# Negated sparse maximum, GpSimd's bias add and a wait moved, and the load of x ahead of the stores

## The diff under test

VectorE: the window's and the compressed branch's maxima are negated by a product of their own (four numbers a row) right after the compressed maximum is taken, before the last top-64 round. The sparse maximum is negated by the reduction itself, so the product behind it goes.

GpSimd: the bias is added to x before the first two shifts instead of after the third value tile's low part, and in the loop GpSimd waits for VectorE's sparse product before it subtracts the first exponential's high part.

SyncE: the stores of a pair's x2 and normalised x2 are issued after the next load of x, not before it.

```diff
--- before.py
+++ after.py
@@ -570,18 +570,22 @@
             wait_apart(sp, normed_ready, n + 2)
             sp.dma_start(normed_pairs[n], normed2[:]).then_inc(normed_free, 16)
 
-        def body(i, front, back, ahead, early=False):
+        def body(i, front, back, ahead):
+
             if ahead:
                 load_x(i + 1)
+            if back:
+                stores(i - 2)
             if front:
                 load_mask(0, i)
                 load_mask(1, i)
             if ahead:
                 load_context(i + 1)
-            if back:
-                store_x2(1, i - 1)
-                store_x2(0, i - 1)
-                store_normed(i - 1)
+
+        def stores(n):
+            store_x2(1, n)
+            store_x2(0, n)
+            store_normed(n)
 
         sp.dma_start(x_in[:], x_pairs[0]).then_inc(x_loaded, 16)
         weights_of["load_folded"](sp)
@@ -590,15 +594,17 @@
         for b in range(2):
             sp.dma_start(mask[:, b, :], mask_rows[0, b]).then_inc(mask_loaded[b], 16)
         ffn_of["load_weights"](sp)
-        body(0, True, False, True, True)
-        with sp.Fori(1, PAIRS - 1) as i:
+        body(0, True, False, True)
+        body(1, True, False, True)
+        with sp.Fori(2, PAIRS - 1) as i:
             body(i, True, True, True)
         body(PAIRS - 1, True, True, False)
+        stores(PAIRS - 2)
 
         sp.wait_ge(fj_full, fj(PAIRS - 1, FJ - 1))
         sp.wait_ge(normed_free, 16 * (3 * 4 + 1))
         ffn_of["load_first"](sp)
-        body(PAIRS, False, True, False)
+        stores(PAIRS - 1)
         for b in range(2):
             sp.wait_ge(x2_free[b], 16 * (PAIRS + 1))
         sp.wait_ge(normed_free, 16 * (PAIRS + 1))
@@ -702,13 +708,15 @@
                 lo(J_VV0, i)
             if back:
                 exp_lo(7, i - 1)
+            if ahead and front:
+                add_output_bias(i + 1)
             if front:
                 shift(0, i)
                 shift(1, i)
                 lo(J_VV1, i)
-            if ahead and front:
-                add_output_bias(i + 1)
-            if front:
+                if back and ahead:
+
+                    pool.wait_ge(sparse_ready, i + 2)
                 exp_lo(0, i)
                 lo(J_VV2, i)
                 shift(2, i)
@@ -1443,16 +1451,16 @@
                 dve.tensor_reduce(comp_in[:], raw[:].rearrange("p b (g f) -> p b g f", f=GROUP), AX,
                                   ALU.add).then_inc(comp_ready, 1)
                 dve.wait_ge(comp_ready, n + 1)
-                dve.tensor_reduce(maxes[:, :, 2], comp_in[:], AX, ALU.max)
+                dve.tensor_reduce(maxes[:, :, 2], comp_in[:], AX, ALU.max).then_inc(max_ready, 1)
+                dve.wait_ge(max_ready, n + 1)
+                dve.tensor_tensor(neg_maxes[:, :, 0:3:2], maxes[:, :, 0:3:2], keep["negs"][:, :, 0:3:2], ALU.mult)
 
             def sparse(n):
                 dve.wait_ge(top_out, n * 16 + 16)
                 dve.scalar_tensor_tensor(sparse_in[:], left[:], NEG, raw[:], ALU.is_equal,
                                          ALU.mult).then_inc(sparse_ready, 1)
                 dve.wait_ge(sparse_ready, n + 1)
-                dve.tensor_reduce(maxes[:, :, 1], sparse_in[:], AX, ALU.max).then_inc(max_ready, 1)
-                dve.wait_ge(max_ready, n + 1)
-                dve.tensor_tensor(neg_maxes[:], maxes[:], keep["negs"][:], ALU.mult).then_inc(softmax_in, 1)
+                dve.tensor_reduce(neg_maxes[:, :, 1], sparse_in[:], AX, ALU.max, negate=True).then_inc(softmax_in, 1)
 
             def mix(n):
```

## The computation

```python
raw = einsum('bqd,bkd->bqk', Q, K) * scale
w_attn = softmax(where(causal, -inf, raw)) @ V
c_attn = softmax(Q @ Kc.T * scale) @ Vc            # Kc, Vc: means of 4 rows
top_vals, top_idx = top_k(raw, 64)
sparse = zeros_like(raw).at[bi, si, top_idx].set(top_vals)
s_attn = softmax(sparse) @ V
x = x + (((w_attn + c_attn + s_attn) / 3) @ Wo + bo)
...
scores = einsum('bhqd,bhkd->bhqk', qh, kh) + attn_mask      # 16 heads
x = x + merge(softmax(scores) @ vh) @ Wo
...
x = x + qlinear(gelu(qlinear(layernorm(x), w1, b1)), w2, b2)
```

## The kernel as it stood

| what | value |
|---|---|
| time, median of 3 runs (range) | 1654.87 us (1651.92 to 1656.31) |
| the profiled execution's own time, and its span | 1657.15 us, 1655.3 us |
| TensorE busy | 1546.7 us, 93% |
| VectorE busy | 1460.6 us, 88% |
| ScalarE busy | 1216.4 us, 73% |
| GpSimd busy | 1074.7 us, 65% |
| chain that ended last, by engine | PE 40%, DVE 35%, issue 12%, ACT 6%, DMA 3%, POOL 2% |
| the same chain, two of its lines | DVE sparse_in L1450 3%, DMA x_in<-in_x_dram 2% |
| x_in from DRAM | 32 transfers, 256.0 KB each, 2.7 us from issue to landing |
| period of the pipeline (spacing of the same line in the chain) | 42.68 us |

### Profiler output for the unedited kernel

The page is one execution under the profiler, slowest core; times in us unless marked ns, Lnnn a source line. Parts: engine busy times, 40 slices in busy tenths (PEclk is TensorE's granted clock), DMA queues, the critical chain, the costliest instruction groups (busy, mean ns, idle before and its releaser), DMA issues.

```text
span 1655.3 us, 52293 instructions
## 1 busy us (share of the span) xinstructions
PE 1546.7 (93%) x15938; PEld 1228.1 (74%) x15946; DVE 1460.6 (88%) x6188; ACT 1216.4 (73%) x2497; POOL 1074.7 (65%) x1168
## 2 busy tenths in 40 slices
PE   6689999999999999999999999999999999779897
PEld 5568888888888788888888888888888887542465
DVE  4779999999999999999999999999999997669876
ACT  4767777777777777777777777777777776469875
POOL 3467777777777777777777777777777777642000
PEclk9789999999999999999999999999999999889999
DMA  6000000000000000000000000000000000246154
GB/s 213 1 18 29 29 29 29 29 26 24 27 29 29 29 29 29 29 22 23 26 29 26 24 29 29 29 29 29 29 29 29 29 29 17 90 103 151 39 178 166
DMA packets 92292, 74.67 MB, mean 45 GB/s; under 512 B 20832, under 2 KB 91744, under 8 KB 92256
## 3 DMA queue, kind: packets, MB, share of 16 engines
q1 hardware_dynamic: 91296, 74.08, 14.5%
q10 hardware_dynamic: 960, 0.13, 0.1%
HBM read 45.36 MB, written 25.17 MB: 43 GB/s over the span
## 4 chain that ended last, share of the span: by engine, by line
PE 40%; DVE 35%; issue 12%; ACT 6%; DMA 3%; POOL 2%; DVEq 1%; SPq 1%; ACTq 0%; POOLq 0%
PE banks L124 10%; PE banks L127 8%; PE banks L128 8%; DVE scores L1379 6%; DVE tile_max L2118 4%; PE banks L906 3%; DVE sparse_in L1450 3%; DVE heads_t_half L1401 2%; PE banks L926 2%; DVE xn L1334 2%; DMA x_in<-in_x_dram 2%; DVE left L1431 2%; PE banks L798 2%; PE banks L2022 2%; DVE g_t_half L1355 2%
## 5 line engine op out<-in xcount | busy, mean ns | idle before, releaser
L646 POOL TENSOR_TENSOR shifted<-scores,score_max 128x512 f32<-128x512 f32 x256 | 266.8, 1048 | 200.4 <-DVE score_max L1379 195.7
L652 POOL TENSOR_TENSOR exp_t<-exp_copy,exp_t 128x512 f16<-128x512 f32 x256 | 303.9, 1187 | 81.0 <-ACT exp_copy L1168 78.5
L1379 DVE CUSTOM_DVE_ANT_0 scores<-banks,mask 128x128 f32<-128x128 f32 x1024 | 232.7, 285 | 6.5 <-PE banks L906 2.9
L638 POOL TENSOR_TENSOR v_nat<-kv_copy,v_nat 128x512 f16<-128x512 f32 x128 | 149.3, 1167 | 44.4 <-ACT kv_copy L1146 44.4
L1143 ACT ACTIVATE q_t<-banks 128x512 f16<-128x512 f32 x128 | 77.1, 603 | 131.4 <-PE banks L128 131.1
L926 PE MATMUL banks<-ident,shifted 128*128 128x128 f32 x1024 | 153.6, 278 | 10.5 <-ACT exp_copy L1168 6.9
L1166 ACT ACTIVATE exp_t<-banks 128x512 f16<-128x512 f32 x256 | 152.6, 596 | 5.7 <-PE banks L116 2.9
L1168 ACT ACTIVATE exp_copy<-banks 128x512 f32<-128x512 f32 x256 | 155.3, 607 | 0.0
L1146 ACT ACTIVATE kv_copy<-banks 128x512 f32<-128x512 f32 x252 | 149.8, 595 | 0.0
L638 POOL TENSOR_TENSOR k_t<-kv_copy,k_t 128x512 f16<-128x512 f32 x124 | 144.2, 1163 | 0.0
L114 PE MATMUL banks<-v_nat,exp_t 128*128 128x66 f16 x1024 | 121.9, 195 | 7.9 <-POOL exp_t L652 3.2
(11 more groups left out here) (276 smaller groups left out, 5117.4 us busy)
## 6 DMA issues: line engine op xcount, KB each, us to landing
x_in<-in_x_dram SPq DMA_DIRECT2D x32, 256.0 KB, 2.7
ctx_in<-in_ctx_dram SPq DMA_DIRECT2D x32, 256.0 KB, 2.6
x_residual<-x SPq DMA_DIRECT2D x64, 128.0 KB, 1.7
x_normalised<-normed SPq DMA_DIRECT2D x32, 256.0 KB, 2.1
shared<-x_normalised SPq DMA_DIRECT2D x8, 1024.0 KB, 7.0
shared<-x_residual SPq DMA_DIRECT2D x16, 512.0 KB, 3.7
out_dram<-shared SPq DMA_DIRECT2D x16, 512.0 KB, 2.9
mask<-in_fside_Bx1xSxS_dram SPq DMA_DIRECT2D x64, 64.0 KB, 2.0
```

What stands on the lines that cost most here:

```text
L638: pool.tensor_tensor(hilo(dst, *at)[LO], src, hilo(dst, *at)[HI], ALU.subtract).then_inc(kv_split, 1)
L646: pool.tensor_tensor(shifted[:, q % 2], scores[:, q % 2], score_max[:, q % 2, :].unsqueeze(2).to_broadcast([P, QUAD, P]), ALU.subtract).th ...
L652: pool.tensor_tensor(exp_t[:, q % 2, LO], exp_copy[:, q % 2], exp_t[:, q % 2, HI], ALU.subtract).then_inc(exp_split, 1)
L1379: op = dve.tensor_tensor_reduce(scores[:, q % 2, h, :], sc_bank(q)[:, tile(h)], mask[:, b, :], 1.0, NEG, ALU.add, ALU.max, score_max[:, q ...
```

## Timing with the edit

New time over old: 0.9895, so faster.

The changed kernel takes 1638.28 us (median of 5 runs, 1637.38 to 1639.46) against 1656.27 us for the kernel before in the same set of runs: a ratio of 0.9895, 95% interval 0.9881 to 0.9909. The profiled execution has a span of 1637.1 us.

A forecast was written before the change was run, and what follows sets the result against it. TensorE (41.80 us busy of a 42.68 us period) was taken to limit VectorE's saving of 1.1 to 2.4 us to 0.8 us a period; 31 times that, 25 us, gave 1630 us, range 1608 to 1648.

The forecast's parts named there:

- VectorE and GpSimd hold each other up at their memory access: VectorE's sparse product and GpSimd's subtraction delay each other; with GpSimd waiting, the product takes 0.45 us, saving 0.9 us.
- The negation saves 0.45 us and 0.2 us comes back: On VectorE, dropping the negation behind the sparse product saves 0.45 us a period; 0.2 us returns earlier in the period.
- The early load of x gives nothing: Load issued some 17 us sooner ends VectorE's 1.31 us wait, but the chain there runs through TensorE, which gains nothing.
- GpSimd's wait costs about 0.5 us and hardly holds anything up: GpSimd loses the bias's 1.42 us from this stretch, pays about 0.5 us waiting, so hardly holds anything up.
- The way to the slower side: GpSimd's wait delays TensorE's product 0.5 us or more, moved negation waits for GpSimd: 31 times 0.3 us, about 1664 us.
- 0.8 us a period, 25 us: Gain counted for the pair loop's period, given TensorE's 0.88 us visible idle time plus small hidden gaps; 31 times, 25 us.

## Review

### Why the prediction was right, and where its sizes were off

**The main cause.** The kernel takes 18 us less (1656.27 to 1638.28) because VectorE gets from the sparse product (which makes `sparse_in` out of `left` and `raw`) to the next mask add 1.42 us sooner in each of the 30 periods of the loop: the product takes 0.42 us in place of 1.34, and the negation of the maxima, 0.51 us, no longer stands behind it. With both put back and all else kept, the kernel took 1657.78 us, a ratio of 1.0007 to the one before. Of the 1.42 us only 0.61 us a period count: the period fell from 42.68 to 42.07 us, and 30 times 0.61 is 18.3 us. Of the rest, 0.67 us are lost at the residual addition that makes x2, because the TensorE product that it adds, cross-attention's output product, ends at 22.15 us of the period where it ended at 22.14; 0.14 us are lost at ScalarE's normalisation of x2.

**"VectorE and GpSimd hold each other up at their memory access": right.** Before, GpSimd's 1.17 us subtraction started 0.10 us ahead of the product, and the product ended 0.27 us after the subtraction. The product was expected at 0.45 us once GpSimd waits, and took 0.42. With GpSimd's wait alone taken away it took 1.31 us again; where VectorE arrived 0.18 us first without any wait it took 0.42 us and GpSimd's subtraction grew from 1.17 to 1.26 us. Who starts first decides who waits. The Trainium skill's page "SBUF — State Buffer", section "Who interferes with whom", says that a VectorE instruction with two inputs in SBUF contends with a GpSimd instruction that reads SBUF, and that the order of issue decides who is blocked; this trace agrees, with 1.34 and 1.31 us for GpSimd first and 0.42 us for VectorE first. The same page says that a tensor_reduce never contends on this chip; the maximum over `sparse_in` took 0.42 us before and after, and before it ended at 820.61 while GpSimd's instruction over it ran on to 821.13.

**"The negation saves 0.45 us and 0.2 us comes back": half right.** The saving of about 0.45 us was there, but 0.43 us came back: the product of four, moved to an earlier place, starts while GpSimd subtracts the high part of a value tile (796.05, 1.12 us long) and ends with it. By the stretch that counts next to nothing of it is left: the sparse product starts at 19.02 us of the period where it started at 18.99.

**"The early load of x gives nothing": right.** The load was issued at 28.98 us of the period before and is issued at 10.83 now, 18 us sooner where 17 were expected, right behind the bias add that reads x and was moved up with it. VectorE's wait of 1.31 us a period disappeared. With the stores put ahead of the load again it came back as 1.25 us and the kernel took 1639.67 us, within 0.1% of the kernel after. The wait took its time out of later waits (the idle time ahead of the attention residual was 17.9 us with the load first and 8.4 us with the stores first). The chain before gave the transfer 2% of the span, 33 us, and removing it was worth nothing that could be measured: the chain names one of several paths that end nearly together.

**"GpSimd's wait costs about 0.5 us and hardly holds anything up": right.** GpSimd stands idle 1.97 us a period ahead of that subtraction, but 1.33 us of this it would wait for ScalarE in any case: without the wait the subtraction starts at 18.88 us of the period, with it at 19.53, so the wait is worth 0.65 us. Before the change it started at 18.89, so moving the bias's 1.41 us away did not make it start sooner. GpSimd has caught up by its third shift, which starts at 21.73 us where it was 22.34.

**The way to the slower side.** The prediction's way to 1664 us had two conditions: GpSimd's subtraction comes 0.5 us or more later, and the moved negation falls on a GpSimd instruction and waits for its end. Both came true (0.64 us later than before; 0.43 us for the product of four), and neither reached the period: the kernel with the shorter last round that has neither the wait nor the moved negation has the same period, 42.07 us.

**"0.8 us a period, 25 us": the mis-sized term.** The period fell by 0.61 us, the kernel by 18 us. The 0.8 us came from TensorE's idle time of 0.88 us a period, which is no measure of what may be gained: in the kernel after TensorE has 42.06 - 41.04 = 1.02 us of it, more than before, and is still what VectorE waits for. That 0.8 lies near 0.61 is luck. A better bound was in the trace of the kernel before: how long after the end of TensorE's output product VectorE started the x2 residual that needs it. The product ended at 821.96 and the residual began at 822.76, so that this one edge allows 0.80 us, of which 0.75 was used.

**Where the next 0.14 us go.** ScalarE's normalisation of x2 comes next, and it needs both GpSimd's `shift` and ScalarE's own queue. Before the change it started 0.11 us behind `shift`, at 26.71 us of the period. After, `shift` is done at 25.86 but the normalisation starts at 26.12, behind four copies that ScalarE makes in a row once TensorE's value product, the context with Wv, is ready (it waits 0.26 us for that one). Before, that row of copies ran 0.51 us later too, because ScalarE's exponentials had waited 1.58 us for the negated maxima. By the spacing of its instructions it would have let the normalisation start at 26.61, an estimate, only 0.10 us ahead of when it did: both ways out of VectorE's stretch ended nearly together. The other kernels say the same of the cap. With the negation put back alone, `shift` is done at 25.96, the normalisation still starts at 26.12 and the period is the same. With GpSimd's wait taken away alone, `shift` is done at 26.08, the normalisation starts at 26.20 and the period is 42.17 us.

**That there is a cap is shown; what sets it is read from the traces.** Shortening the last round of the top 64 by 0.30 us a period changed the kernel after not at all (1638.94 us) and lengthened the wait for TensorE by 0.30 us. The same shortening on the kernel with both VectorE parts put back gave 20 us (1657.78 to 1637.86). Five kernels with different work and waits on VectorE (the one after, the one with the negation put back, the one with the stores ahead of the load, and the two with the shorter round) have the same period of 42.06 to 42.07 us, and in all five the normalisation starts at 26.11 or 26.12 us of it. The parts of the change don't add up for the same reason: undoing the wait alone costs 3.9 us, undoing the negation alone 1.2 us, which is within the spread of the runs, and undoing both 19.5 us. So the cap seems to lie with TensorE's value product and the ScalarE copies behind it, and not only with the output product. No run here took one of the copies away, so this isn't tested.

### What to carry to other kernels

Before pricing work that is taken off an engine, look at the next instructions downstream that need two engines, and read at each of them how much later the relieved one arrives than the other: the smallest of these gaps bounds the gain, and the rest turns into a new wait. When an instruction of VectorE that reads two SBUF tiles takes a multiple of its usual time, look whether a GpSimd instruction was under way when it started and ended shortly before it; one semaphore wait, or arriving 0.3 us sooner, gave the difference back here. Parts of a change that feed the same slack must be undone together as well as alone, or each looks nearly worthless.

### What the runs showed of the hardware that was not expected

A start 0.10 to 0.13 us behind GpSimd's costs the product 0.9 us; a start 0.18 us ahead costs it nothing and GpSimd 0.09 us. One sum gives all these losses: the later one loses what is left of the earlier one's instruction when it starts, less 0.14 or 0.15 us. For the product that is 1.07 us left and 0.92 lost before the change, and 1.04 left and 0.89 lost with GpSimd's wait taken away; for GpSimd's subtraction behind the product, 0.24 left and 0.09 lost. A product of four or six numbers a row is held up like a large one. It takes 0.17 us alone (the product of the same form that makes the weights; that four numbers take the same is assumed) and took 0.43, 0.51, 0.56 and 0.78 us with 0.40, 0.49, 0.53 and 0.76 us of GpSimd's instruction left. Negating inside the maximum's reduction is free: 421 or 422 ns with and without it.
